# Order of the first turned block, the leaky product and its activation in a graph-attention row

**Profile.** How to read it: one execution, slowest core, us unless ns; L and a number is a source line. 1 busy time by engine, 2 the same in 40 slices (tenths; PEclk the granted TensorE clock), 3 DMA queues, 4 the chain that set the end, 5 groups by cost and what they waited for, 6 DMA issues and landing times.

```text
span 1480.5 us, 24998 instructions
## 1 busy us (share of the span) xinstructions
PE 1432.6 (97%) x8921; PEld 1116.4 (75%) x9013; DVE 1207.1 (82%) x1671; ACT 983.4 (66%) x1113; POOL 435.7 (29%) x239
## 2 busy tenths in 40 slices
PE   5999999999999999789999999999999999999999
PEld 3555555555555444779999999999999999999998
DVE  5666456655554768899999999999999999999991
ACT  3333211111111223789999999999999999999995
POOL 0000044444541100043333333333333333333330
PEclk9999999999999999999999999999999999999999
DMA  7999899988889998545555555555555555555500
GB/s 253 298 294 313 288 349 320 324 317 325 315 322 371 391 353 304 202 145 179 178 178 180 184 186 186 179 181 184 183 180 183 185 183 182 178 177 179 184 17 8
DMA packets 114388, 338.19 MB, mean 228 GB/s; under 512 B 9632, under 2 KB 58784, under 8 KB 89760
## 3 DMA queue, kind: packets, MB, share of 16 engines
q1 hardware_dynamic: 82656, 312.37, 62.1%
q10 hardware_dynamic: 31680, 25.17, 5.1%
HBM read 321.77 MB, written 15.73 MB: 228 GB/s over the span
## 4 chain that ended last, share of the span: by engine, by line
PE 84%; ACT 6%; DVE 6%; issue 3%; ACTq 0%; DMA 0%; DVEq 0%
PE psum L1054 34%; PE psum L915 24%; PE psum L1042 13%; ACT probT L734 3%; PE psum L989 2%; PE psum L928 1%; PE psum L997 1%; PE psum L913 1%; PE psum L911 1%; PE psum L912 1%; ACT scratch L590 1%; DVE scratch L1282 1%; PE psum L1029 1%; DVE moments L1139 1%; PE psum L947 1%
## 5 line engine op out<-in xcount | busy, mean ns | idle before, releaser
L1054 PEld LDWEIGHTS psum<-feats,probT 128*128 128x128 f32 x4416 | 514.3, 192 | 41.7 <-ACT probT L734 29.0
L1054 PE MATMUL psum<-feats,probT 128*128 128x128 f32 x4416 | 527.6, 276 | 6.8 <-ACT probT L734 3.7
L915 PE MATMUL psum<-ring_mem,gated 128*128 128x512 f32 x1008 | 448.2, 592 | 0.9 <-DVE gated L1272 0.9
L915 PEld LDWEIGHTS psum<-ring_mem,gated 128*128 128x128 f32 x1008 | 189.2, 190 | 205.9 <-issue 200.5
L734 ACT ACTIVATE probT<-psum 128x1024 f32<-128x1024 f32 x288 | 288.0, 1016 | 20.0 <-PE psum L1042 8.0
L524 POOL TENSOR_SCALAR mask<-stage 128x1024 uint8<-128x1024 f32 x46 | 127.4, 2769 | 373.1 <-DVE lows L1460 373.1
L524 POOL TENSOR_SCALAR mask<-early 128x1024 uint8<-128x1024 f32 x44 | 121.8, 2769 | 252.2 <-DVE lows L1460 252.2
L1042 PE MATMUL psum<-ident,stage 128*128 128x128 f32 x1152 | 141.7, 273 | 0.4 <-ACT stage L725 0.4
L725 ACT ACTIVATE stage<-stage,lows 128x3072 f32<-128x3072 f32 x48 | 137.0, 2854 | 0.0
L1042 PEld LDWEIGHTS psum<-ident,stage 128*128 128x128 f32 x1152 | 128.0, 141 | 6.7 <-issue 5.6
L1042 PE MATMUL psum<-ident,early 128*128 128x128 f32 x1056 | 129.9, 273 | 0.0
(11 more groups left out here) (142 smaller groups left out, 1630.2 us busy)
## 6 DMA issues: line engine op xcount, KB each, us to landing
ring_mem<-in_adj_cols_dram SPq DMA_DIRECT2D x144, 1024.0 KB, 6.2
early<-in_adj_dram SPq DMA_DIRECT2D x72, 512.0 KB, 4.2
stage<-in_adj_dram SPq DMA_DIRECT2D x72, 512.0 KB, 4.3
early<-in_adj_dram SPq DMA_DIRECT2D x24, 1024.0 KB, 4.9
stage<-in_adj_dram SPq DMA_DIRECT2D x24, 1024.0 KB, 4.9
early<-in_adj_dram SPq DMA_DIRECT2D x48, 256.0 KB, 2.9
stage<-in_adj_dram SPq DMA_DIRECT2D x48, 256.0 KB, 2.9
scratch<-carry ACTq DMA_DIRECT2D x12, 768.0 KB, 8.0
```

The source lines that it names most:

```text
L915: mm = pe.matmul(acc0[g % 3], gated[:, c * CB + j, :], slot0[:, j, :], start=c == 0 and j == 0, stop=stop)
L1054: mm = pe.matmul(acc1[j % 2], probT[u % 2][:, t * P:(t + 1) * P], feats[:, blk, :], start=blk == 0, stop=blk == NT - 1)
```

**Timings so far.**

| | before |
|---|---|
| median of 3 runs | 1482.71 us (1482.13 to 1485.75) |
| profiled execution: time, span | 1482.31 us, 1480.5 us |
| PE busy | 1432.6 us (97%) |
| PEld busy | 1116.4 us (75%) |
| DVE busy | 1207.1 us (82%) |
| ACT busy | 983.4 us (66%) |
| POOL busy | 435.7 us (29%) |
| chain that ended last | PE 84%, ACT 6%, DVE 6%, issue 3% |

**Computes.**

```
h = maximum(layernorm(x), 0)
H = h @ W.T + b;  s = H @ a_s;  r = H @ a_r
e = leaky_relu(A * s + A * r.T, negative_slope=0.2)
att = softmax(where(A > 0, e, -9e15), axis=1)
x = x + att @ H
```

**Patch.** In `cycle`, ScalarE's copy of a row's turned block 0 (`row_unit(i, m - 1, 0)`) moves ahead of the Relu of the leaky step (`relus`). In `row`, TensorE turns block 0 ahead of the opening product (`open_leaky`), and gathers block 0 ahead of `add_r`. No instruction is added or removed.

```diff
@@ cycle (ScalarE)
                 exps(i, m - 1, 0)
                 scale_out(i, m - 2)
+                row_unit(i, m - 1, 0)
                 if left(2):
                     relus(i, 2 * m + 2)
-                row_unit(i, m - 1, 0)
                 row_unit(i, m - 1, 1)
@@ row (TensorE)
                     gather_row(i, j - 1, RU - 1)
+                turn_row(i, j, 0)
                 if more:
                     open_leaky(n)
-                turn_row(i, j, 0)
                 turn_row(i, j, 1)
+                gather_row(i, j, 0)
                 if more:
                     add_r(n, 0)
-                gather_row(i, j, 0)
                 turn_row(i, j, 2)
```

**Effect.** Change in run time: +1.8%.

The changed kernel takes 1509.07 us (median of 4 runs, 1508.47 to 1509.83), the kernel before 1482.69 us (median of 4, 1482.13 to 1485.75): a ratio of 1.0175, 95% interval 1.0162 to 1.0187, so 26.4 us slower.

A forecast was written before the change was run, and what follows sets the result against it. The prediction took a full ScalarE to set the attention rows: 45 rows x 0.7 us of added idle = 32 us, 1482.7 + 32 = 1514 us, between 1502 and 1524, with 88% on slower by over 0.3%.

The forecast's parts named there:

- The gap: ScalarE between scaling and copy of turned block 0: restart at 1010.78 to 1010.93 instead of 1010.09, 0.7 to 0.84 us more idle a row.
- that sum: Ahead of ScalarE's copy of block 0: eight transposes, about 0.9 us, then 0.23 to 0.38 us until it starts.
- The 0.38 us: Delay from the end of a turn to the start of ScalarE's copy waiting for it, read from 1010.76 to 1011.14.
- The price of the gap: Attention rows: any idle time added to ScalarE lengthens the row; 45 rows x 0.7 = 32 us.
- all else in it is back to back: ScalarE's row timeline: apart from one 0.25 us gap ahead of the leaky activation (L712), no operation waits.
- three engines nearly full at once: Attention rows, window of 18.12 us: ScalarE busy 17.82, TensorE 17.87, VectorE all of it.
- The rival: ScalarE follows TensorE, which sets the row; 0.3 us ahead of gather 0 comes back, 1469 us; faster by over 0.3%: 6%.
- the 0.3: Time in us the matmuls really lose ahead of gather 0 each row; 45 x 0.3 = 13.5 us.
- what is taken away ahead of gather 0: TensorE's wait there, 0.64 us of weight load a row; mostly hidden behind a full ScalarE, so removing it pays nothing.

**Why the forecast held, and where its reasons did not.**

**The cause.** In the changed kernel ScalarE finishes a row's first exponential and then has to copy a block that TensorE can only turn from that exponential. Before, the Relu of the leaky step stood there, whose opening product TensorE had ready 0.25 us later; now ScalarE is idle for 1.08 us. Back to back, ScalarE's work in a row takes 17.65 us (512.36 us of busy time over the 29 rows in 543.60 us); with the idle 1.08 us that is 18.73 us, the measured row, where the row before took 18.11 us. The kernel went from 1482.69 to 1509.07 us. Two results carry this. With two of ScalarE's masks a row made 512 columns narrower, about 0.9 us less work a row (part of the masking is left out), the changed kernel took 1482.45 us, although a gap of 0.73 us was still in its queue, while the kernel before took 1482.17 us, unchanged: a gap in ScalarE costs only where ScalarE's work and the gap are together longer than the row of the other engines. The other theory was that TensorE pays, as the opening product no longer fills its wait for the exponential, 0.68 us a row. With ScalarE's copy moved alone, the product filled that wait and the kernel took 1529.05 us; with the turn moved as well, TensorE waited 0.23 us ahead of it and the time was 1529.08 us, the same. And with ScalarE's narrower masks the changed kernel's TensorE no longer waited there at all. Its idle time came from ScalarE being late and is not what costs.

**The gap.** The forecast was that turning first would start the turn no sooner, as it waits for the exponential, and that ScalarE would be idle 0.7 to 0.84 us more a row. It was 0.83 us more, 1.08 against 0.25. The parts of that sum were not right, and it was luck that they cancelled. The forecast took 0.9 us for the eight transposes and 0.23 to 0.38 us from their end to the start of the copy; in the changed kernel they took 1.09 us and the copy started 0.11 us after them. The 0.38 us was a misreading. In the kernel before, the copy that began so long after the turn stood behind the Relu, which kept ScalarE busy until 1011.21; first the Relu and that copy, then the transposes and the copy of the changed kernel:

```profile
1010.09 1.12 ACT L712 ACTIVATE psum<-r_row,s_col 128x1024 f32<-128x1024 f32 x1 [0.25 <-PE psum L989]
...
1011.14 1.92 ACT L734 ACTIVATE probT<-psum 128x1024 f32<-128x1024 f32 x2
```

```profile
1116.34 1.09 PE L1042 MATMUL psum<-ident,stage 128*128 128x128 f32 x8 [0.68 <-ACT stage L725]
...
1117.54 1.03 ACT L734 ACTIVATE probT<-psum 128x1024 f32<-128x1024 f32 x1 [1.08 <-PE psum L1042]
```

**The price of the gap.** The forecast said that ScalarE is full and that any idle time added to it lengthens the row. It took 0.7 us a row, 32 us in all, for 1514 us, between 1502 and 1524; measured were 1509.07. The term measured 0.62 us by the rows and 0.60 by the spans (26.9 us over 45 rows). Two errors partly cancelled here too: by the forecast's own rule the 0.83 us of added gap would have cost 45 x 0.83 = 37 us, for 1520 us, but it used the low end of its 0.7 to 0.84. The step that failed is "all else in it is back to back". The kernel before had small waits in ScalarE without an entry in brackets in the timeline. Three of its operations, with the end of one and the start of the next:

```profile
1056.92 0.20 ACT L755 ACTIVATE rinv<-log_sums 128x1 f32<-128x1 f32 x1
1057.18 1.02 ACT L734 ACTIVATE probT<-psum 128x1024 f32<-128x1024 f32 x1
1058.10 2.00 ACT L656 ACTIVATE mask<-stage,ones 128x2048 uint8<-128x2048 f32 x1
```

The first two of them in the changed kernel:

```profile
1109.45 0.20 ACT L755 ACTIVATE rinv<-log_sums 128x1 f32<-128x1 f32 x1
1109.54 1.03 ACT L734 ACTIVATE probT<-psum 128x1024 f32<-128x1024 f32 x1
```

From the start of the inversion to the start of the copy it was 0.26 us before and is 0.09 after: 0.17 us of waiting that the longer gap swallowed. In the kernel before with the narrower masks this wait is long enough for an entry, 0.47 us, and its releaser is TensorE's gather (L1055 there), which frees the buffer that the copy writes. A second hidden wait stood ahead of the scaling, 0.13 to 0.32 us after the read of the accumulator began, where it is 0.09 to 0.10 after. From that read to the operation behind the scaling it was 0.76 us before (1009.33 to 1010.09) and is 1.55 after (1115.99 to 1117.54), 0.79 more; less the 0.17, that makes the 0.62 us by which the row grew. Said otherwise, ScalarE had 0.46 us a row to spare (18.11 less 17.65), of which the forecast saw only the 0.25.

The Trainium skill says in "Perfetto Trace Analysis", Per-instruction lifecycle, that waiting for semaphores lies outside the profiled window of an operation, and that the next operation may start its prefetch before the one ahead has had its writes acknowledged. The trace agrees: operations that truly follow each other overlap by about 0.1 us here (1057.18 + 1.02 against 1058.10), so two that just touch are already hiding a wait.

**What set the row before.** The forecast gave three engines nearly full at once, and treated ScalarE as the one that counts. It was not. ScalarE relieved of 0.9 us a row gave 1482.17 us, and VectorE, busy 543.60 of 543.60 us, relieved of 0.6 us a row gave 1482.24 us. The row went from 18.11 to 18.10 us with VectorE relieved. VectorE's own rows took 18.15 us in the kernel before (its PSUM product, L1445, starts at 762.34 and 28 rows later at 1270.53): it works ahead of the others and fell back by 0.04 us a row in this stretch without holding them up. What points to TensorE is that the chain that ended last runs over its matmuls all through a row (1009.48 to 1027.59 us) but for one copy by ScalarE; no run shortened its work, so this is not shown. The Trainium skill, in "Perfetto Trace Analysis", Identifying the Most-Contended Engine, judges VectorE, ScalarE and GpSimd by occupancy, and TensorE by other measures, and advises to optimise the engine with the highest one first. Of these three that was VectorE, and shortening its work gave nothing. The measurement decides: with engines this level, full occupancy does not show that an engine is the limit.

**The other side.** The rival was that ScalarE follows TensorE, and that removing TensorE's wait ahead of gather 0 would give 0.3 us a row back, 1469 us. No row shows the 0.3: TensorE's matmuls ended at 1012.05 us and the gather began at 1012.20, so 0.15 us was to be had there, 45 x 0.15 = 7 us. The wait did go, from 29.0 us to 1.0 in all 4416 weight loads, and TensorE waited 0.68 us ahead of the turn instead. Its premise was nearer the truth than the forecast allowed: cutting ScalarE's work from the kernel before showed that ScalarE was not what set the row. Its conclusion fell because the change adds more to ScalarE than ScalarE had to spare.

**What the forecast did not weigh.** It did not price the parts apart, and it held that what is taken away ahead of gather 0 pays nothing. Moving only ScalarE's copy cost 46.3 us, only TensorE's turn 57.3 us against the 1483.81 us of the kernel before that was run beside it. With both of them moved it was 1529.08 us, and the gather ahead of `add_r` brought that down to 1509.07, 20 us; moved alone it was not run. Without it `add_r` waits 0.9 us for the displaced Relu, and TensorE is then late enough to hold ScalarE up once more, 0.36 us ahead of the copy of block 4.

**What to carry to other kernels.**

Where an engine is nearly full and another engine must answer one of its operations, let the next in its queue be one that does not need the answer; here the Relu covered the time in which the first block was turned, and the changed order left it bare. Before counting a gap as a loss, compare the starts of its operations with those of a stretch in which they follow each other without a wait, since short waits show no gap, and find by cutting the work of each engine in turn which has time to spare: the same cut was worth 26.6 us in one order and nothing in the other. And an order of two queues is one decision: two of its moves, each made alone, were worse than all three together.

**What the runs showed of the hardware.**

VectorE's product (L1433, two SBUF inputs over 2048 columns) takes 2.34 us, but 2.54 us where GpSimd's residual add (L536) runs beside it; of the 22 products between 900 and 1100 us in the kernel before, the 11 beside that add take 2.54 or 2.55 us and the other 11 take 2.34. Two rows of its timeline:

```profile
1001.27 0.82 POOL L536 TENSOR_TENSOR scratch<-scratch 128x128 f32<-128x128 f32 x1
...
1001.70 2.54 DVE L1433 SCALAR_TENSOR_TENSOR stage<-r_row,s_col,stage 128x2048 f32<-128x2048 f32 x1
```

In the changed kernel the product comes later, at 1107.56 us, when that add (1106.25 to 1107.07) is over, and none of its 92 products takes more than 2.36 us:

```profile
1106.25 0.82 POOL L536 TENSOR_TENSOR scratch<-scratch 128x128 f32<-128x128 f32 x1
...
1107.56 2.35 DVE L1433 SCALAR_TENSOR_TENSOR early<-r_row,s_col,early 128x2048 f32<-128x2048 f32 x1 [0.81 <-ACT mask L656]
```

The Trainium skill states in "GPSIMD Engine Reference", section 1, Specifications, that GpSimd shares its SBUF interfaces with VectorE and contends with VectorE's operations that have two SBUF inputs; these rows agree, at 0.2 us an operation, though no run here took the add away. By this, 0.2 us a row of VectorE's full occupancy before was contention and not work.

A round trip from ScalarE to TensorE and back took 1.55 us in the changed kernel, from the start of the read of the exponential's accumulator (1115.99) to the start of the copy (1117.54): 0.35 us to the first transpose, 1.09 us for eight transposes, whose end the profile models, and 0.11 us to the copy.
